# A two-layer graph attention kernel on one core: stacked score operands laid out in two halves of 64 partitions, filled by four copies a head

### Which function is being tuned?

```python
# layer 1, 8 heads of 32 features; h is the normalised, rectified input
m = h @ map_w.T + map_b
n = sem / norm                       # sem: m split by heads
cos = einsum('bhsd,bhtd->bhst', n, n)
cos_adj = (cos > 0.1)
q = (m @ q_w.T + q_b)...             # split by heads
k = (m @ k_w.T + k_b)...
scores = einsum('bhsd,bhtd->bhst', q, k) / sqrt(32)
p_attn = softmax(where(mask, -1e10, scores)) * keep
adj = cos_adj * p_attn               # then adj @ values, gcn_W, relu, / (sum + 1)
```

### Which lines change?

The 128 rows of a head hold the same four products in another order: rows with a high stationary operand take partitions 0 to 63 and rows with a low one partitions 64 to 127. In a half, each feature takes two neighbouring partitions. One copy of a half writes the stationary slots (each source row twice), one the moving slots (high and low of `n` and `k`).

```diff
-    STACK_DMAS = 5
+    STACK_DMAS = 4
...
                 for j in range(HC1):
-                    for r, (stat, mov) in enumerate(((0, 0), (0, 1), (1, 1))):
-
-                        src = parts[j:P:HC1, stat, 0:2, :]
-                        row, kind = src.ap[0][0], 3 * tokens
-                        src = bass.AP(src.tensor, src.offset, [[row, D1], [(mov - stat) * kind + tokens, 2], [1, 2 * tokens]])
-                        sp.dma_start(stacks[r:P:4, c, j, :, :].bitcast(F32).rearrange("p (s w) n -> p s (w n)", s=2),
-                                     src).then_inc(stacked[c][j], DMA)
-                    sp.dma_start(stacks[3:P:4, c, j, 0:2, :].bitcast(F32), parts[j:P:HC1, 1, 0:2, :]).then_inc(stacked[c][j], DMA)
-                    sp.dma_start(stacks[3:P:4, c, j, 2:4, :].bitcast(F32), parts[j:P:HC1, 0, 1:3, :]).then_inc(stacked[c][j], DMA)
+                    for kind in range(2):
+
+                        rows = stacks[P // 2 * kind:P // 2 * (kind + 1), c, j, :, :].bitcast(F32).rearrange(
+                            "p (s w) n -> p s (w n)", s=2)
+                        src = parts[j:P:HC1, kind, 0:2, :]
+                        row = src.ap[0][0]
+                        sp.dma_start(rows[:, 0, :], bass.AP(src.tensor, src.offset, [[row, D1], [0, 2], [1, 2 * tokens]])
+                                     ).then_inc(stacked[c][j], DMA)
+                        src = parts[j:P:HC1, 0, 1:3, :]
+                        sp.dma_start(rows[:, 1, :], bass.AP(src.tensor, src.offset, [[row, D1], [3 * tokens, 2], [1, 2 * tokens]])
+                                     ).then_inc(stacked[c][j], DMA)
```

### What does the profiler show before the change?

How to read it: one execution, slowest core, us unless ns; L and a number is a source line. 1 busy time by engine, 2 the same in 40 slices (tenths; PEclk the granted TensorE clock), 3 DMA queues, 4 the chain that set the end, 5 groups by cost and what they waited for, 6 DMA issues and landing times.

```text
span 1671.5 us, 39777 instructions
## 1 busy us (share of the span) xinstructions
PE 1520.2 (91%) x13612; PEld 1192.8 (71%) x13612; DVE 1055.1 (63%) x3389; ACT 1174.1 (70%) x2773; POOL 986.0 (59%) x1272
## 2 busy tenths in 40 slices
PE   5886999999899999999989999999989999999797
PEld 4674777777677777777777777777767777777665
DVE  3332666767666666757667575675766667566587
ACT  3553777867777776777867777686777777677587
POOL 6767674756747476674756657475664747653420
PEclk9997999999999999999999999999999999999899
DMA  4002323333222332223233212332223233213150
GB/s 126 14 13 103 138 102 139 115 115 104 92 97 102 139 115 102 80 96 122 111 140 115 96 58 102 140 114 114 97 94 103 102 140 115 102 57 131 67 205 24
DMA packets 88949, 172.99 MB, mean 103 GB/s; under 512 B 12464, under 2 KB 55984, under 8 KB 88752
## 3 DMA queue, kind: packets, MB, share of 16 engines
q1 hardware_dynamic: 88752, 170.46, 27.7%
HBM read 27.81 MB, written 8.39 MB: 22 GB/s over the span
## 4 chain that ended last, share of the span: by engine, by line
PE 57%; issue 13%; ACT 12%; POOL 11%; DVE 6%; DMA 0%; DVEq 0%; POOLq 0%; ACTq 0%
PE work L457 15%; PE turn L437 10%; PE work L509 6%; ACT prob L760 6%; PE work L515 6%; PE score L471 6%; PE score L483 5%; PE score L478 5%; ACT prob_t L769 4%; POOL x_kept L899 2%; DVE prob L648 2%; PE work L593 2%; DVE prob L636 2%; PE work L437 2%; POOL h_low L886 1%
## 5 line engine op out<-in xcount | busy, mean ns | idle before, releaser
L636 DVE CUSTOM_DVE_ANT_0 prob<-score,mask_sb 128x512 f32<-128x512 f32 x768 | 524.7, 685 | 364.3 <-PE score L478 275.4
L760 ACT ACTIVATE prob<-prob,row_min 128x512 f32<-128x512 f32 x768 | 559.7, 729 | 130.0 <-DVE row_min L636 128.1
L769 ACT COPY prob_t<-turn 128x512 f32<-128x512 f32 x768 | 447.2, 584 | 251.2 <-PE turn L437 249.8
L437 PE MATMUL turn<-ident,prob 128*128 128x128 f32 x3072 | 467.4, 275 | 19.2 <-POOL prob L933 10.3
L437 PEld LDWEIGHTS turn<-ident,prob 128*128 128x128 f32 x3072 | 379.2, 141 | 114.1 <-DVE prob L648 19.3
L648 DVE SCALAR_TENSOR_TENSOR prob<-score,prob 128x512 f32<-128x512 f32 x512 | 349.2, 685 | 4.3 <-PE score L483 3.4
L933 POOL TENSOR_SCALAR prob<-prob,sum 128x512 f32<-128x512 f32 x256 | 177.6, 696 | 188.9 <-DVE sum L644 181.6
L483 PE MATMUL score<-stacks 128*128 128x512 f32 x512 | 220.7, 436 | 28.0 <-DVE prob L648 25.7
L478 PE MATMUL score<-stacks 128*128 128x512 f32 x512 | 237.7, 465 | 1.7 <-DVE row_min L636 1.6
L509 PE MATMUL work<-prob_t,v_sb 128*64 128x128 f32 x2048 | 141.2, 280 | 28.7 <-ACT prob_t L769 25.9
L471 PE MATMUL score<-k_parts,q_parts 64*128 64x512 f32 x1024 | 154.4, 419 | 13.0 <-DVE prob L648 8.1
(11 more groups left out here) (100 smaller groups left out, 2278.0 us busy)
## 6 DMA issues: line engine op xcount, KB each, us to landing
stacks<-parts SPq DMA_DIRECT2D x384, 256.0 KB, 2.5
stacks<-parts SPq DMA_DIRECT2D x256, 128.0 KB, 2.2
tok<-x_dram SPq DMA_DIRECT2D x16, 512.0 KB, 3.8
adj_raw<-adj_dram SPq DMA_DIRECT2D x32, 256.0 KB, 4.6
x_kept<-x_dram SPq DMA_DIRECT2D x16, 512.0 KB, 4.0
out_dram<-x_kept SPq DMA_DIRECT2D x16, 512.0 KB, 3.1
tok_v<-wq_dram SPq DMA_DIRECT2D x1, 256.0 KB, 4.6
tok_v<-wk_dram SPq DMA_DIRECT2D x1, 256.0 KB, 4.8
```

The source lines that it names most:

```text
L437: return nc.tensor.transpose(dst, src, ident[:, :])
L636: nc.vector.tensor_tensor_reduce(out=prob[:, r, :], in0=score_bank[plan.score_ring[u.n] % SCORE_BANKS][:, :], in1=(mask0, mask1)[layer][:, ...
L760: nc.scalar.activation(prob[:, r, :], prob[:, r, :], ACT.Exp, bias=row_min[:, r:r + 1], scale=-1.0, accum_out=total).then_inc(exped, 1)
L769: nc.scalar.copy(prob_t[:, u.n % TURN_RING].rearrange("p c q -> p (c q)"), turn_bank[u.n % 2][:, :]).then_inc(turn_copied, 1)
```

### How long did it take before?

| what | value |
|---|---|
| median of 3 runs | 1671.05 us (1664.54 to 1672.3) |
| the profiled execution's own time | 1673.27 us |
| its span | 1671.5 us |
| TensorE busy | 1520.2 us (91%) |
| ScalarE / VectorE / GpSimd busy | 1174.1 / 1055.1 / 986.0 us |
| mean granted clock | 0.984 |
| chain that ended last | PE 57%, issue 13%, ACT 12%, POOL 11%, DVE 6%, DMA 0% |
| DMA queue 1 | 88752 packets, 170.46 MB, 27.7% of 16 engines |
| idle of the stacks' readers, whole run | "issue" 66.1 us, DVE L648 63.7 us, DVE L636 6.8 us |

### What was predicted before the run?

The prediction took an engine-side chain as the bound (TensorE 57% of the span, DMA 0%), with the stack copies off the path. 1671 us less 0 to 1 of GpSimd's waits gave 1670.5 us, 8 in 10 between 1663 and 1678.

### Did it help?

The edit cost 11.4% of the run time.

| | before | after |
|---|---|---|
| median | 1669.06 us (4 runs) | 1858.87 us (4 runs) |
| the profiled execution's span | 1671.5 us | 1856.0 us |
| TensorE busy | 1520.2 us | 1554.0 us |
| mean granted clock | 0.984 | 0.936 |
| DMA queue 1, share of 16 engines | 27.7% | 61.9% |

The ratio is 1.1142, with a 95% interval of 1.1108 to 1.1175. All lines after the edit moved down by three or less (L478 became L481, L369 to L372 became L371 and L374, L884 became L887).

The account below looks back on a forecast made before the run.

Parts of the forecast that it names:

- the issues and the matmuls: Stack copies on SyncE's queue: 0.61 us an issue, a group's issuing 2.5 us sooner; matmuls stay 479 and 398 ns; off path.
- the sum: Whole kernel: 1671 us less 0 to 1 us of GpSimd's waits for the copies, giving 1670.5 us.
- The DMA engines' 0.74 share during a group: Stack transfers before the change: they already held 0.74 of the DMA engines at 291 GB/s during a group.
- elsewhere a group has tens of us before its reader, which would hide even that: Groups outside graph 0: slack of tens of us before the reader, hiding a 4 MB group of 28 us rather than 14.
- the strongest way to the other side: Copies into 64 adjacent partitions at half rate, 28 us a group: 1681 us; slower by over 0.5% given 0.10.
- the two waits that were already there: GpSimd's only waits for the stack copies, 4.5 us together; at most a few us could shorten, counted as 0 to 1.
- the prediction's own 14 us more a group: Stack copies at half rate: a 4 MB group takes 28 us rather than 14.
- The wait of TensorE that the prediction named: Graph 0, third and fourth heads: at half rate they land after their first readers, and TensorE waits some 5 us.

### Why was the prediction wrong?

The prediction forecast no difference, 1670.5 us in a range of 1663 to 1678. The kernel took 1858.87 us, a ratio of 1.1142 (1.1108 to 1.1175).

**The main cause.** SyncE copies the split operands from the tile `parts` into the tile `stacks`, 4 MB in a group for each chunk of four heads. Each copy now writes 64 adjacent partitions, and such writes go at 121 to 130 GB/s where copies spread over all 128 went at 333 when issued back to back. GpSimd, which overwrites `parts` once they are read, had about 6 us of slack behind a group, and the group now takes 16 us longer to land. With the same four copies a head, but the two kinds on even and odd partitions, the kernel took 1672.0 us, 0.9999 (0.9985 to 1.0013) of the kernel before. With the five old copies sent to 32 adjacent partitions each it took 1854.34 us (one run). So placement alone makes nearly the whole loss, and neither the count nor the shape of the copies matters for it.

The Trainium skill, page "SBUF — State Buffer", section "Door 1: The DMA port swizzle", gives the rule: partitions 0 to 31 and 0 to 63 reach the same 8 of the 16 ports of SBUF. The runs agree in kind: in batches of 4 MB copied behind the end of the kernel, 32 and 64 adjacent partitions were equally slow (35.4 and 34.8 us, 12.5 when spread). By the 27.2 GB/s a port that this page of the Trainium skill states, an estimate for 4 MB on 8 ports is 19 us. The batches that read from one half came near it (22.9 and 24 us), but writing one half from sources spread over all partitions took 34.8 us, slower than that estimate, and here the measurement decides. The section "Can I just issue two DMAs to hit both halves?" of the same page of the Trainium skill says no, with a gain of only 6% measured. The run agrees: copies to the two halves in turn took 34.8 us as well, no gain at all.

**Right: the issues and the matmuls.** The prediction said that an issue costs 0.61 us, that a group's issuing ends about 2.5 us sooner, that the matmuls on the stacks stay at 479 and 398 ns, and that none of this is on the path. They measured 0.60 us, 479 and 397 ns; the issuing of the first graph's group shrank from 13.0 to 10.3 us; and with the four copies spread evenly the kernel gained nothing. In the changed kernel the issues did come onto the chain that ended last (9% of the span), but ahead of the slow copies, and not by their own cost.

**Failed: the sum took the transfers as unchanged.** Its terms were issues and matmuls only; it had the same bytes in fewer copies and no term for where they go. The median landing went from 2.5 to 14.6 us, and a chunk's group of 4 MB from 16 to 32.2 us between first issue and last landing. The DMA engines' 0.74 share during a group, which the prediction had before it, meant that no large loss of rate could be hidden in them.

**Failed: "elsewhere a group has tens of us before its reader, which would hide even that."** The prediction did name copies into 64 adjacent partitions as the strongest way to the other side, and put the group at 28 us, near the measured 32.2. It priced this at 1681 us, 11 us of loss for 190 us measured. The rate was not what was mis-sized, but the slack. It counted the reader of the stacks, TensorE, and of GpSimd only the two waits that were already there. The party that waits first is GpSimd, which has to keep `parts` until the copies have read them, and which came only 6 us after the last landing in a steady graph. By the prediction's own 14 us more a group, less these 6, an estimate is 8 us in each of 16 graphs, about 130 us. The two waits of GpSimd before, 4.5 us in all and both in the last two graphs, say how often the copies were late and nothing of how nearly. The wait of TensorE that the prediction named, in the first graph, did come: 12.3 us in three waits, for the 5 us forecast. In the changed kernel GpSimd waited 200.5 us in 17 waits, 9 to 13 us in each steady graph, and a steady graph took 109.8 us where it had taken 99.3. TensorE idled 147.5 us behind GpSimd's scaling of the weights (10.3 before) and 34.4 us directly on copies, in the first graph and at the end. Its busy time grew by 33.8 us at a mean granted clock of 0.936, down from 0.984.

That the waits for chunk 0's copies carry the loss was tested: with chunk 0's stacks spread and chunk 1's left in halves, half of the groups stayed slow and the DMA engines 48.1% busy, but GpSimd waited 3.8 us and the kernel took 1682.48 us, a ratio of 1.0062. Spreading chunk 0's copies alone took 176 us off the time, and the slow half that stayed cost 10.5 us against the kernel before.

**Open.** Why writing one half from spread sources costs a factor of 2.8 over spread writes, and from sources in the same half only 1.9, isn't settled. The issues of the two batches that read from one half took 1.3 us each instead of 0.6, so that these batches were also fed more slowly. In their middle the DMA engines were still 0.96 and 0.95 busy, which speaks against feeding as the whole reason, but no run with slowed issues was made. Where the 10.5 us of the kernel with only chunk 0 spread arise is known in part: 7.7 us are lost ahead of the first output store, where TensorE stopped for 2.98 us for nothing that the profile shows and its clock fell, and 2.6 us are a wait of TensorE for the last graph's chunk 1.

### What carries over to other kernels?

Whenever an edit moves where a DMA writes or reads inside SBUF, price the transfer anew by the partitions that it spans. The same bytes took 2.8 times as long here (34.8 against 12.5 us), and a stride over all 128 partitions (even and odd rows here) gives the same four copies for nothing. A transfer's slack is the smallest over all that wait for it, those who wait to overwrite its source too: read it as the gap between landing and the next instruction of each, since a small total of waits doesn't show it.

### What did the runs show of the hardware that was not expected?

- Copies inside SBUF of 4 MB into 64 adjacent partitions ran at 121 GB/s with the DMA engines 96% busy, spread ones at 333 to 336 GB/s, where the issues of 0.65 us each already made up 10.4 of the 12.5 us.
- Adjacent sources cost as well: from partitions 0 to 63 to every second partition 182 GB/s, where spread sources gave 336.
- Alternating whole copies between the two halves gained nothing (34.8 and 34.8 us).
